# First attention pass: the weights of the gathered rows are read from a PSUM bank

## The diff under test

After the exponential of a chunk, ScalarE copies the 256 columns of EX into PSUM bank 6 (EXP) and signals w_done. `weigh` waits for w_done in place of ex_done, and its multiplication takes the exponentials from EXP. As EXP is single, the copy waits until `weigh` has read the last step of the chunk before; the exponential itself no longer waits for y_done. ScalarE's own copy of the weights into column 16 of Y still reads EX.

```diff
@@ -589,6 +589,7 @@
             CH = SETS // 4
             RS, W = 6, 136
             B7 = PS[:, 3584:4096]
+            EXP = PS[:, 3072:3328]
             G = A[:, 256:256 + RG * 1088]
             o = 256 + RG * 1088
             DB = [A[:, o + 1024 * i:o + 1024 * (i + 1)] for i in range(2)]
@@ -623,9 +624,9 @@
             s_kd = [sem(f"f_kd{q}") for q in range(2)]
             (mt_done, s_ab, mm_done, read_done, e_done, t1_done, x_done, mask_done, f_done, t2_done, r_done, d_ready,
              fx_done, pq_ready, t3_done, p_done, d_done, t4_done, ex_done, scale_done, m_done, y_done, sum_done,
-             add_done, copy_done, s_row) = (sem("f_" + x) for x in (
+             add_done, copy_done, s_row, w_done) = (sem("f_" + x) for x in (
                  "mt", "ab", "mm", "rd", "e", "t1", "x", "mask", "f", "t2", "r", "dr", "fx", "pr", "t3", "p", "d", "t4",
-                 "ex", "sc", "m", "y", "sum", "add", "cp", "row"))
+                 "ex", "sc", "m", "y", "sum", "add", "cp", "row", "w"))
             rows = drel_rows.rearrange("j e -> (j e)").unsqueeze(0)
             slots = key_rows.rearrange("j (g e) -> (j g) e", g=2)
 
@@ -718,8 +719,11 @@
                             act.wait_ge(t4_done, c + 1)
                             if c >= 2:
                                 act.wait_ge(copy_done, 4 * (c - 1))
-                                act.wait_ge(y_done, 4 * (c - 1))
                             nc.scalar.activation(EX[c % 2], B7[:, 128:384], ACT.Exp).then_inc(ex_done, 1)
+                            act.wait_ge(ex_done, c + 1)
+                            if c:
+                                act.wait_ge(y_done, 4 * c)
+                            nc.scalar.copy(EXP, EX[c % 2]).then_inc(w_done, 1)
 
                 @block.vector
                 def _(dve):
@@ -833,9 +837,9 @@
                                                     drel[:, 8 * s + k:8 * s + k + 1], None, ALU.is_equal)
                         ins.then_inc(m_done, 1)
                         c, q = s // 4, s % 4
-                        dve.wait_ge(ex_done, c + 1)
+                        dve.wait_ge(w_done, c + 1)
                         dve.wait_ge(full[s % RG], 128 * (s // RG + 1))
-                        w = EX[c % 2].rearrange("p (h j) -> p j h", j=32)[:, 8 * q:8 * q + 8, :]
+                        w = EXP.rearrange("p (h j) -> p j h", j=32)[:, 8 * q:8 * q + 8, :]
                         g = G[:, (s % RG) * 1088:(s % RG + 1) * 1088].rearrange("p (k f) -> p k f", f=136)
                         dve.tensor_tensor(Y[s % 2][:, :, :, 0:16],
                                           g[:, :, 0:D].rearrange("p k (h c) -> p k h c", h=8), bc_in(w, 16), ALU.mult
```

## What the kernel has to compute

```python
xl = (x @ W).reshape(N, H, C)                      # H = 8, C = 16
e = leaky_relu(a_src[src] + a_dst[dst], 0.2)       # one score for each edge and head
m = segment_max(e, dst)
ex = exp(e - m[dst])
alpha = ex / (segment_sum(ex, dst) + 1e-16)
out = segment_sum(alpha[:, :, None] * xl[src], dst)
```

## The kernel as it stood

| what | value |
|---|---|
| time, median of 3 | 5885.82 us |
| profiled execution: its own time | 5884.68 us |
| profiled execution: span | 5882.9 us |
| mean granted TensorE clock | 0.694 of full speed |
| GpSimd busy, whole span | 4027.1 us (68%) |
| TensorE busy, whole span | 3452.0 us (59%) |
| VectorE busy, whole span | 2626.2 us (45%) |
| ScalarE busy, whole span | 1433.8 us (24%) |
| gathers of the first attention pass (L678), 832 of them | 878.3 us busy, issued from 53.6 to 1184.3 us |

### One profiled run, no edit

One profiled execution on the slowest core, in us unless ns is written; L12 is line 12 of the kernel. 1 busy time (PEld: TensorE's weight loads), 2 busy tenths in 40 slices (PEclk: granted clock), 3 DMA queues, 4 the chain that ended last, 5 costly groups with the idle time before them and its releaser, 6 DMA issues. The chain is left out here.

```text
span 5882.9 us, 73316 instructions
## 1 busy us (share of the span) xinstructions
PE 3452.0 (59%) x18984; PEld 3130.5 (53%) x18984; DVE 2626.2 (45%) x8721; ACT 1433.8 (24%) x3431; POOL 4027.1 (68%) x4127
## 2 busy tenths in 40 slices
PE   3677677764533334777777776667666743333334
PEld 3666676642433333577777765656656633333334
DVE  4556656563222222433333356777777651111113
ACT  2222222210000000333333335565666410000001
POOL 6777777706777777577777717777777437777772
PEclk6555555577665665877777788999999865555557
DMA  4333333313222211322222225555555311111111
GB/s 125 103 99 100 103 100 103 100 71 122 63 64 63 62 53 50 137 59 60 60 60 60 60 84 164 158 160 159 159 159 159 82 45 53 53 53 53 53 53 30
DMA packets 392258, 522.43 MB, mean 89 GB/s; under 512 B 105211, under 2 KB 275922, under 8 KB 391498
## 3 DMA queue, kind: packets, MB, share of 16 engines
q0 software_dynamic: 131200, 271.80, 17.1%
q1 hardware_dynamic: 257993, 245.82, 13.4%
q10 hardware_dynamic: 2689, 0.36, 0.0%
HBM read 473.64 MB, written 50.76 MB: 89 GB/s over the span
## 5 line engine op out<-in xcount | busy, mean ns | idle before, releaser
L1044 PE MATMUL PS<-arena,att 128*128 x3328 | 735.5, 412 | 1218.2 <-DMA arena<-tab_h,HT 617.7
L1044 PEld LDWEIGHTS PS<-arena,att 128*128 128x128 f32 x3328 | 685.4, 315 | 1269.9 <-issue 1269.9
L678 POOL DMA_INDIRECT arena<-tab,idx_a x832 | 878.3, 1056 | 259.5 <-issue 253.4
L1507 POOL DMA_INDIRECT arena<-tab_x,idx_a x880 | 832.1, 946 | 314.8 <-issue 266.9
L990 POOL DMA_INDIRECT arena<-tab_rel,idx_b x782 | 760.9, 973 | 397.3 <-issue 238.1
L990 POOL DMA_INDIRECT arena<-tab_h,HT x782 | 746.8, 955 | 301.6 <-issue 237.9
L491 POOL DMA_INDIRECT arena<-tab_rel,idx_b x782 | 740.9, 947 | 274.8 <-issue 238.0
L1021 DVE TENSOR_SCALAR att<-iota_row,drel 128x128 f32<-128x128 f32 x832 | 179.8, 303 | 815.6 <-PE PS L1044 815.3
L1017 DVE TENSOR_SCALAR att<-iota_row,drel,wgt 128x128 f32<-128x128 f32 x832 | 222.6, 367 | 693.3 <-PE PS L1044 693.2
L583 DVE TENSOR_TENSOR arena<-arena,PS 128x128 f32 x832 | 240.5, 289 | 599.2 <-PE PS L547 525.6
L543 PE MATMUL PS<-arena,att 128*128 x1664 | 368.0, 361 | 228.4 <-DMA arena<-tab_rel,idx_b 205.6
(11 more groups left out here) (358 smaller groups left out, 5315.3 us busy)
## 6 DMA issues: line engine op xcount, KB each, us to landing
arena<-pair_d SPq DMA_DIRECT2D x220, 256.0 KB
arena<-tab_u SPq DMA_DIRECT2D x880, 64.0 KB
arena<-drel_rows SPq DMA_DIRECT2D x104, 512.0 KB
tab_rel<-arena SPq DMA_DIRECT2D x50, 512.0 KB
arena<-tab_rel,idx_b POOLq DMA_INDIRECT x1564, 2.5
arena<-tab_x,idx_a POOLq DMA_INDIRECT x880
arena<-tab,idx_a POOLq DMA_INDIRECT x832
arena<-tab_h,HT POOLq DMA_INDIRECT x782
```

Source lines behind the costliest of these rows:

```text
L678: pool.indirect_dma_start(out=G[:, o:o + 136], out_offset=None, in_=tab0, in_offset=bass.IndirectOffsetOnAxis(ap=idx_src[:, 8 * s + k:8 * ...
L1044: ins = nc.tensor.matmul(acc, M[s % RM][:, k * P:(k + 1) * P], G[:, bass.ds(e * (2 * D) + g * D, D)], start=False, stop=True, skip_group_c ...
L1507: pool.indirect_dma_start(out=G[:, o:o + D], out_offset=None, in_=tab_x, in_offset=bass.IndirectOffsetOnAxis(ap=idx_pair[:, 4 * g + u:4 * ...
```

## Expected

The prediction took GpSimd's issue of gathers to bound the first attention pass. Saving 0.58 us in each of 104 steps, 60 us, from 5885.8 us gave about 5826 us, 8 times in 10 between 5803 and 5852 us.

## Timing with the edit

Faster: a run takes 1.0% less time than it did.

The changed kernel takes 5823.3 us (median of 6 runs, 5818.45 to 5826.86) where the kernel before took 5884.43 us (6 runs, 5875.53 to 5885.98): a ratio of 0.9898, with a 95% interval of 0.9886 to 0.9911. That is 61.1 us less, and the forecast was 60 us less.

The account below looks back on a forecast made before the run.

Parts of the forecast that it names:

- GpSimd's gathers bound the pass: First attention pass: GpSimd's issue of 832 gathers, busy 878.3 us, sets the pace; VectorE waits for rows, 2.9 us a step.
- One input in PSUM frees GpSimd: Multiplication of gathered rows: with one input in PSUM it no longer holds back gathers, 0.95 us each instead of 1.53 us.
- The size, 0.58 us for each of 104 steps, 60 us: First attention pass: nearly every multiplication meets one gather's start; 1.53 - 0.95 = 0.58 us saved per step, 60 us in all.
- that ceiling: Most the change could save: the excess of all 832 gathers over undisturbed ones, 832 x (1.056 - 0.95) = 88 us.
- The copy fits beside the rest: ScalarE's added copy per chunk, 26 of about 0.39 us, fits in the 1.97 us between exponential and next multiplication.
- The way to the other side: Multiplication disturbs gathers from PSUM too, and the late copy delays VectorE about 1 us a chunk: 5912 us; slower, chance 0.05.

## Looking back

### Why the prediction was right

**The main cause.** In the first attention pass the multiplication of the gathered rows by their exponentials had both inputs in SBUF, and a gather that began while it ran could not get past its beginning on GpSimd, which sets the pace of the pass, until it was over. With the exponentials in PSUM the 832 gathers are busy 821.5 us where they were busy 878.3 us, 56.8 us less, and the kernel takes 5823.3 us where it took 5884.43 us. With the same program and only the copy's destination put back into SBUF, the time was 0.9997 of before and the gathers took 880.2 us.

**GpSimd's gathers bound the pass: held.** All but 7.0 of the 63.0 us by which the profiled span shrank had been won when the last multiplication began. Adding a second multiplication from PSUM to each step, 125 us of VectorE work, left the gathers at 824.0 us and cost about 11.5 us, of which 8.8 us came after the last gather.

**One input in PSUM frees GpSimd: held.** That the multiplication would behave like VectorE's additions from PSUM to the accumulator, beside which a gather took 0.95 us, was an inference from one pair of rows. Before the change the gathers that begin inside a multiplication took 1.52 us in the mean, after it they take 0.95 us. In two further runs of the changed kernel VectorE did each multiplication twice, and they differ only in the memory from which the extra one takes its exponentials: with PSUM the kernel took 5846.39 us, with SBUF 61.3 us more. The Trainium skill, on the page SBUF — State Buffer in the section Who interferes with whom, says that a VectorE instruction with two SBUF inputs contends with a GpSimd instruction that reads SBUF, and one with at most one SBUF input, outside VectorE's 2-port modes, does not. The trace agrees for the multiplication, by the 1.52 and 0.95 us; a gather reads its row numbers from SBUF (idx_a). In the section SBUF: two separate sides, the same page of the Trainium skill has it that whichever of the two starts first keeps the shared ports for the whole instruction, while the other blocks fully. The gathers agree: with the copy put back into SBUF, gathers that began 0.51 and 0.63 us into a multiplication ended 0.84 and 0.83 us after it. The multiplication shows no such blocking: before the change it took 1.20 to 1.22 us, also where a gather was under way when it began.

**The size, 0.58 us for each of 104 steps, 60 us: the time lost by a gather held, the count was too high.** One gather was taken for all, and the mean over the pass is 0.57 us. But only 94 gathers began within a multiplication, as the last eight steps are weighed when no gather is left; that term was worth 53.1 us. Some 3.7 us more came on balance from gathers elsewhere, which the forecast had not counted: 5.5 us from those at the one-hot matrices, which VectorE builds just before each multiplication, less about 2 us at others. So it is partly luck that 60 us agrees so closely with the 61.1 us measured. The 4 us between 56.8 and 61.1 us are not explained; by the interval of the ratio, 0.9886 to 0.9911, the gain lies between 52 and 67 us.

**Not all the excess of the gathers was won back, as forecast.** The forecast put that ceiling at 88 us. The gathers still take 821.5 - 832 x 0.952 = 29 us more than undisturbed ones. In the trace four fifths of that, 23.3 us, falls on gathers that begin while the one-hot matrices are built, or up to 0.35 us ahead of them; that they cause it was not tried.

**The copy fits beside the rest: held.** It takes 0.38 us on ScalarE and ended 1.56 us before the multiplication that waited for it in the stretch shown. In the run with the copy into SBUF, which had the copy and its waits without the gain, the time did not move from before (0.9997, 0.9987 to 1.0006). The way to the other side, a copy that holds VectorE up by 1 us in each of 26 chunks, did not appear.

### What to carry to other kernels

Where GpSimd's issue of indirect DMAs sets the pace, look on the timeline for gathers that are longer than the shortest, and for the VectorE instruction in which they begin; if it has two inputs in SBUF, moving the smaller one to PSUM can give back that delay (here all of 53.1 us), even though VectorE gets no faster. Price it by the mean excess of those gathers times their number (94 here, not the 104 multiplications), and check with a run that changes only the memory of that input. A long wait of VectorE for the gathered rows says that work may be added to it while gathers run, but not behind the last one: of the 11.5 us that a doubled multiplication cost here, 8.8 us fell there.

### What the runs showed of the hardware

Only the beginning of a gather was sensitive. One that was 0.40 us old when the multiplication began took its usual 0.95 us, while one that began 0.50 us into it took 1.53 us. All 94 gathers of before that began inside a multiplication ended 0.82 to 0.83 us after the end of an instruction with two SBUF inputs, wherever in it they had begun: 70 after the multiplication, 24 after the shorter scalar_tensor_tensor (0.29 us) that VectorE ran right behind it. Other instructions with two SBUF inputs seem to do the same: 23 gathers of before that began during a scan of VectorE (0.69 us) ended 0.75 to 0.76 us after it; no run took that scan out. The blocking was one-sided here: before the change the multiplication took 1.20 to 1.22 us, whether a gather was under way or not.
